# Four held group buffers, two of them loaded from within the projection, and block masks of two 64-column halves

## The chip, the cores and the metric

One core of a Trainium2 chip runs the whole program. The time is device microseconds for one execution. The metric is the median of the runs, and the profile is of one more execution, with its own time.

## The reference

The input x has 4 sequences of 1024 rows and 256 columns. The kernel computes x + s * g. Here s is causal attention of the normalised x with 16 heads of 16, and g is the silu of a mixture of 8 experts, of which two act on each row. The part of it that the change touches is the attention of one sequence:

```python
q = q * cos + rotate_half(q) * sin
k = k * cos + rotate_half(k) * sin
scores = einsum('bhqd,bhkd->bhqk', q, k) * scale
scores = where(k_pos > q_pos, -inf, scores)
attn = softmax(scores)
out = einsum('bhqk,bhkd->bhqd', attn, v)
```

## The kernel before

The program has three stages with a barrier of all engines between them: `project`, `attention`, `experts_and_ending`.

**Projection.** 32 tiles of 128 rows go through a pipeline of steps. For step n, ACT and DVE centre and scale tile n, PE turns it (n-1) and multiplies it by the weights (n-2), DVE does the rotation and ACT copies the values to `vaug` (n-4), ACT and DVE split q and k in halves in `aug` (n-4 and n-5). SP stores `vaug` to `v_d` (L173) and `aug` to `qk_d` (L179). Both have four buffers: ACT waits at L239 and L246 until the store of four tiles before has landed. Tiles 0 to 7 are the first sequence.

**Attention.** A group is four heads of one sequence, so there are 16 groups, and groups 0 to 3 are of the first sequence. Its inputs are kT and qz (L594 and L595, transposes by DMA from `qk_d`) and `vt` (L596, from `v_d`), each with three buffers, `g % 3`. SP loads three groups when attention starts, before anything else. Load g+3 waits until the values of group g are done, which is at unit 5 of group g+1.

A group has 40 units (`UNITS`): a block of 128 keys against 128 to 512 queries, one or two heads each. For unit k, PE computes the scores of group g (L948) in one half of its rows, and beside it, in the other half, the products for row maxima of a later unit (L929): `maximum_beside` gives unit k+18 of group g+1, or from k = 22 on of group g+2. The first use of a buffer of group g+2 is thus unit 22 of group g. ACT takes the exponential of the scores to `probs` (L723), DVE takes the maxima (L736), and both give the bank back. The order of the six banks is fixed in `RING_ORDER`. PE multiplies `probs` by `vt` in 20 chunks (L986) at the units of `CHUNK_AT`. DVE joins the maxima (L743), PE turns them, DVE copies them (L753, L755) and SP writes them to rows of qz (L602).

**Masks.** 24 units touch the diagonal, eight of them with two heads. There, two more products (L931 and L933 for maxima, L950 and L952 for scores) add -2^120 over the block of 128 columns: one product of 64 rows over 128 columns, one over 64. Each has its own 64 x 128 weights.

**The start of attention.** DVE runs a chain of routing steps for the experts (`route`, L819 on). After each it takes one thing from `first_rows`: the 40 maxima of group 0, its join and copy, and 18 maxima of group 1. PE computes these with `maxima_ahead`, after `ones_set`, `load[0]` and `zeroed` (POOL's memsets of the fourth part of `vt`, L633). After the 14th routing step DVE waits for `exped`, an exponential of ACT (L700). ACT does it after four weight pieces (`SIZED_FIRST`): `size(m)` waits for piece m of the experts' weights, takes its absolute value (L692) and fetches piece m+3 (L687). `EARLY` = 16 pieces go before the first scores, then two in a group, at units 12 and 32, to 24. POOL adds them, and DVE takes their maxima in group 6 and makes the scales at the start of group 7.

Of the kernel before, what the change touches and what calls it, by code (L numbers as in the profile page):

```python
# [5 lines left out]
F32 = mybir.dt.float32  # L6
# [17 lines left out]
QG = 3 * D + E  # L24

# [33 lines left out]

def project(nc, bank, x, wqg, rope_cos, rope_sin, ident_h, ident32_h, masks_h, qk_d, v_d, ident, ident_f, masks, xall, xhl, logits,  # L60
            pow2, ranks_h, small_h, rank_f, small, token_ids, xhl_id):

    with ExitStack() as ctx:
# [48 lines left out]
        FIRST = 8  # L112

# [26 lines left out]
        def _(sp):  # L140
# [23 lines left out]
            def step(n, u):  # L164
# [9 lines left out]
                v = (u - REST) % 4  # L174
                if live(tq):

                    sp.wait_ge(s["qk_lo"], tq.times(1, 1))
                    passed(tq)
                    sp.dma_start(qk_d[bass.ds(row_q, P), :].rearrange("t (a x) -> t a x", a=2),  # L179
                                 aug[:, v, 0:2 * AUG_PITCH].rearrange("p (a x) -> p a x", a=2)[:, :, 0:H * 4 * HD]).then_inc(s["qk_out%d" % v], 16)  # L180
# [196 lines left out]
GROUPS = 16  # L377
GH = 4
# [115 lines left out]
EARLY = 16  # L494
# [7 lines left out]
def attention(nc, psum, qk_d, v_d, o_d, ident, ident_f, masks, pow2, w_all, xg_d, wts, escale, xhl, logits, rank_f, small, gates,  # L502
              slot_of, expert_of, xhl_id):


    with ExitStack() as ctx:
# [7 lines left out]
        kT = [sb(f"kT{n}", [P, 2, S], F16) for n in range(3)]  # L514
        qz = [sb(f"qz{n}", [P, 2, S], F16) for n in range(3)]
        vt = [sb(f"vt{n}", [P, NB, (GH - 1) * VCOLS + 32], F32) for n in range(3)]
# [36 lines left out]
        load = [sem(f"load{n}") for n in range(3)]  # L553
        rows_in = [sem(f"rows_in{n}") for n in range(3)]
# [36 lines left out]
        def _(sp):  # L591
            def start(g):
                at, rows_of = g % 4 * GH, slice(g // 4 * S, g // 4 * S + S)
                sp.dma_start_transpose(kT[g % 3][:], qk_d[rows_of, H * 64 + at * 64:H * 64 + (at + GH) * 64]).then_inc(load[g % 3], 16)  # L594
                sp.dma_start_transpose(qz[g % 3][:], qk_d[rows_of, at * 64:(at + GH) * 64]).then_inc(load[g % 3], 16)  # L595
                sp.dma_start(vt[g % 3][:, :, 0:GH * VCOLS], v_d[rows_of, at * VCOLS:(at + GH) * VCOLS].rearrange("(n p) d -> p n d", p=P)).then_inc(load[g % 3], 16)  # L596

            def rows(g):

                sp.wait_ge(rows_copied, g + 1)  # L600
                for part in range(2):
                    sp.dma_start(qz[g % 3][48 + part:P:64, :, :], max_rows[part * GH * NB:(part + 1) * GH * NB, :]).then_inc(rows_in[g % 3], 16)  # L602
# [5 lines left out]
            for g in range(3):  # L608
                start(g)
            rows(0)  # L610
            for g in range(GROUPS):
                if g + 1 < GROUPS:
                    rows(g + 1)
                if g >= 1:
                    store(g - 1)
                if g + 3 < GROUPS:

                    sp.wait_ge(v_done, max(VALUES_TAKEN[g, n] for n in range(NV)))
                    start(g + 3)
# [5 lines left out]
        def _(pool):  # L625
# [6 lines left out]
            for n in range(3):  # L632
                pool.memset(vt[n][:, :, GH * VCOLS:], 0.0).then_inc(zeroed, 1)  # L633
# [95 lines left out]
        def _(dve):  # L729
# [16 lines left out]
            def copy_rows(g):  # L746
                n = g + 1
                if g >= 1:

                    dve.wait_ge(rows_in[(g - 1) % 3], 32 * ((g - 1) // 3 + 1))  # L750
# [164 lines left out]
        def _(pe):  # L915
            STEPS = [(n, step) for n in range(2) for step in range(3)]

            def maxima(g, p, n, step):

                j, c, heads = MAXIMA[p]  # L920
                i, ps, b, (lo, hi) = NB - 1 - j, bank[SLOT["M", g, p]], g % 3, part_columns(j, c)
# [8 lines left out]
                elif step == 1:  # L930
                    m = pe.matmul(ps[:, end - P:end], masks[r, 0], masks[r, 2], start=False, stop=False)  # L931
                else:
                    m = pe.matmul(ps[:, end - P // 2:end], masks[r, 1], masks[r, 3, P // 2:P], start=False, stop=True)  # L933
# [3 lines left out]
            def scores(g, k, n, step):  # L937

                part, j, c, heads = UNITS[k]
                ps, b, (lo, hi) = bank[SLOT["S", g, k]], g % 3, part_columns(j, c)  # L940
# [8 lines left out]
                elif step == 1:  # L949
                    m = pe.matmul(ps[:, at:at + P], masks[r, 1], masks[r, 5], start=False, stop=False)  # L950
                else:
                    m = pe.matmul(ps[:, at:at + P // 2], masks[r, 0], masks[r, 4, 0:P // 2], start=False, stop=True)  # L952
# [23 lines left out]
            def values(g, chunk):  # L976
# [8 lines left out]
                for h in range(GH):  # L985
                    m = pe.matmul(pv[c][32 * h:32 * h + 32, lo:hi], vt[g % 3][:, j, h * VCOLS:h * VCOLS + 32], probs[(NV * g + part) % PROBS][:, h, lo:hi],  # L986
# [18 lines left out]
            pe.wait_ge(zeroed, 4)  # L1005
# [9 lines left out]
            for g in range(GROUPS):  # L1015
                for k in range(NU):
                    beside = maximum_beside(g, k)
                    slot_free(("S", g, k))
                    if k == 0:

                        pe.wait_ge(rows_in[g % 3], 32 * (g // 3 + 1))
                    if beside:
                        slot_free(("M", *beside))
                        if beside[1] == 0:

                            pe.wait_ge(load[beside[0] % 3], 48 * (beside[0] // 3 + 1))
# [340 lines left out]
def moe_attention_kernel(nc, x, wqkvg, w1t, w3t, w2t, woutt, rope_cos, rope_sin, ident16, ident32, mask_values, ranks_f, small, token_ids, spare_rows, out):  # L1367
# [7 lines left out]
    with ExitStack() as ctx:  # L1375
        def sb(name, shape, dt):
# [13 lines left out]
        bank = [psum[:, n, :] for n in range(8)]  # L1390
        experts_w = (w1t, w3t, w2t)
        project(nc, bank, x, wqkvg, rope_cos, rope_sin, ident16, ident32, mask_values, qk_d, v_d, ident, ident_f, masks,
                xall, xhl, logits, pow2, ranks_f, small, rank_f, small_sb, token_ids, xhl_id)
        attention(nc, psum, qk_d, v_d, o_d, ident, ident_f, masks, pow2, w_all, xg_d, experts_w, escale, xhl, logits,
                  rank_f, small_sb, gates, slot_of, expert_of, xhl_id)
# [3 lines left out]
def constants():  # L1399
# [6 lines left out]
    masks = np.zeros((2, P // 2, 6, P), np.float32)  # L1406
    for half in range(2):
        at = r[half * P // 2:(half + 1) * P // 2]
        masks[:, :, half] = np.where(r[None] == at[:, None], 2.0 ** 60, 0)
        masks[:, :, 2 + half] = np.where(r[None] > at[:, None], -2.0 ** 60, 0)  # L1410
        masks[:, :, 4 + half] = np.where(r[None] < at[:, None], -2.0 ** 60, 0)
# [36 lines left out]
```

## Time and profile before

| | us |
|---|---|
| median of 3 runs | 1005.18 (1004.93 to 1007.92) |
| profiled execution | 1007.03 |
| its span | 1005.0 |
| PE busy | 859.0 (85%) |
| DVE busy | 677.2 (67%) |
| ACT busy | 656.4 (65%) |
| POOL busy | 350.1 (35%) |
| mean granted clock of PE | 0.94 |

The stages by their times in the span: projection to 128.8, attention to 634.7, the rest to 1005.0. In a row of a timeline a queue's name with q (SPq) is an issue of a DMA, and the number after the start is its duration. The bracket at the end of a row tells how long the engine had been idle before it, and what released it.

### The profile page before, as it was taken

To read this page: it belongs to the slowest core of one execution; us is meant where nothing else is said; L and a number is where in the kernel's file an instruction comes from. 1 tells how busy PE (TensorE), PEld (TensorE's weight loads), DVE (VectorE), ACT (ScalarE), POOL (GpSimd) and SP (SyncE) were. 2 spreads that over 40 slices of the span, in tenths; PEclk is the share of its full clock that TensorE was granted. 3 is DMA by queue.
4 is the path that set the end of the run, shared out by engine and by line. 5 is a ranking of instruction groups with operands and counts; after the bars stand their busy time and mean duration, and the time that the engine had idled before them with its cause. 6 is when DMAs were issued, how large, how long until landed. Compare 5 with 4: busy or idle time off the path is not lost. (4 is left out here: it accounts for less than half of the span.)

```text
span 1005.0 us, 27010 instructions
## 1 busy us (share of the span) xinstructions
PE 859.0 (85%) x9802; PEld 546.4 (54%) x9803; DVE 677.2 (67%) x1355; ACT 656.4 (65%) x1185; POOL 350.1 (35%) x310
## 2 busy tenths in 40 slices
PE   1788604697899999999999999698999999999994
PEld 0355302243344444344444443587888888888883
DVE  5899909987799999899999950233343333433348
ACT  2699723497799988889899998333344344444465
POOL 1000000657789501799899100022222222222200
PEclk9899855599899999999999998799999999999997
DMA  9266699646843323555665300575423222232186
GB/s 246 97 236 239 250 207 236 226 130 175 204 109 67 66 67 80 106 151 150 146 149 129 66 14 12 108 208 150 115 63 73 63 68 68 63 72 64 48 278 240
DMA packets 220956, 131.58 MB, mean 131 GB/s; under 512 B 166848, under 2 KB 200128, under 8 KB 220864
## 3 DMA queue, kind: packets, MB, share of 16 engines
q1 hardware_dynamic: 201344, 84.63, 34.1%
q0 software_dynamic: 10944, 33.08, 10.0%
q10 hardware_dynamic: 8576, 12.58, 4.4%
q8 instruction: 65, 1.06, 0.5%
q14 instruction: 27, 0.22, 0.1%
HBM read 52.89 MB, written 50.11 MB: 102 GB/s over the span
## 5 line engine op out<-in xcount | busy, mean ns | idle before, releaser
L723 ACT ACTIVATE probs<-psum,scales 128x512 f32<-128x512 f32 (+2 forms) x640 | 368.3, 665 | 58.6 <-PE psum L952 36.9
L736 DVE TENSOR_REDUCE row_max<-psum 128x1 f32<-128x512 f32 (+3 forms) x640 | 369.2, 632 | 52.4 <-PE psum L933 42.5
L929 PE MATMUL psum<-kT,qz 64*128 64x512 f16 (+3 forms) x768 | 222.0, 348 | 50.4 <-DMA vt<-v_d 33.6
L948 PE MATMUL psum<-qz,kT 64*128 64x512 f16 (+3 forms) x768 | 220.0, 334 | 22.6 <-DMA vt<-v_d 10.7
L1320 PE MATMUL psum<-xgT,w_all 128*128 128x256 f16 x1872 | 213.2, 274 | 11.9 <-DMA xgT<-xg_d 7.6
L1320 PEld LDWEIGHTS psum<-xgT,w_all 128*128 x1872 | 183.6, 98 | 35.4 <-issue 13.3
L986 PE MATMUL psum<-probs,vt 128*32 128x256 f32 (+1 forms) x2560 | 195.1, 378 | 1.1 <-ACT probs L723 1.1
L1194 POOL DMA_INDIRECT y_d<-ysb,row_of x78 | 75.0, 961 | 326.7 <-issue 178.6
L948 PEld LDWEIGHTS psum<-qz,kT 64*128 64x128 f16 x768 | 68.6, 94 | 162.1 <-ACT probs L723 100.7
L1265 DVE SCALAR_TENSOR_TENSOR hf<-psum,escale,sil 128x512 f32<-128x512 f32 x78 | 58.6, 751 | 115.9 <-ACT sil L1208 113.9
L1214 ACT ACTIVATE hh<-hf 128x512 f16<-128x512 f32 x78 | 49.1, 629 | 93.5 <-DVE hf L1265 91.6
L1334 PE MATMUL psum<-w_all,hh 128*128 x624 | 108.6, 273 | 1.1 <-issue 0.5
L1208 ACT ACTIVATE sil<-psum,escale 128x512 f32<-128x512 f32 x78 | 53.5, 686 | 80.6 <-PE psum L1320 80.5
L931 PE MATMUL psum<-masks 64*128 64x128 bf16 x512 | 101.6, 227 | 0.0
L950 PE MATMUL psum<-masks 64*128 64x128 bf16 x512 | 100.9, 218 | 0.0
L929 PEld LDWEIGHTS psum<-kT,qz 64*128 64x128 f16 x768 | 69.1, 95 | 58.2 <-issue 34.4
L933 PE MATMUL psum<-masks 64*128 64x64 bf16 x512 | 91.7, 197 | 0.0
L952 PE MATMUL psum<-masks 64*128 64x64 bf16 x512 | 91.4, 190 | 0.0
L1267 DVE TENSOR_TENSOR hl<-hf,hh 128x512 f16<-128x512 f32 x78 | 54.0, 692 | 55.5 <-ACT hh L1214 55.5
L644 POOL DMA_INDIRECT xg_d<-w_all,slot_of x64 | 62.0, 969 | 67.8 <-DVE slot_of L867 48.6
L1334 PE MATMUL psum<-w_all,hl 128*128 x312 | 85.0, 273 | 0.0
L986 PEld LDWEIGHTS psum<-probs,vt 128*32 128x32 f32 x2560 | 51.0, 109 | 52.3 <-issue 22.2
(160 smaller groups left out, 1257.6 us busy)
## 6 DMA issues: line engine op xcount, KB each, us to landing
qk_d<-aug SPq DMA_DIRECT2D x32, 512.0 KB, 3.1
w_all<-y_d SPq DMA_DIRECT2D x32, 256.0 KB, 6.0
v_d<-vaug SPq DMA_DIRECT2D x32, 136.0 KB, 2.9
vt<-v_d SPq DMA_DIRECT2D x16, 272.0 KB, 4.2
w_all<-in_x SPq DMA_DIRECT2D x4, 1024.0 KB, 8.3
stage<-in_w1t ACTq DMA_DIRECT2D x8, 512.0 KB, 5.3
stage<-in_w3t ACTq DMA_DIRECT2D x8, 512.0 KB
stage<-in_w2t ACTq DMA_DIRECT2D x8, 512.0 KB, 5.4
```

What stands on the lines that cost most here:

```text
L723: act.activation(to, unit_view(SLOT["S", g, k], heads, hi - lo), ACT.Exp, scale=score_scale).then_inc(s_taken, 1)
L736: dve.tensor_reduce(row_max[:, 1 - c, place(heads[0]):place(heads[-1]) + 1, i], view, AX, ALU.max).then_inc(m_taken, 1)
L929: m = pe.matmul(ps[:, n * w:end], qz[b][r, h // 2, i * P:(i + 1) * P], kT[b][r, h // 2, k0:k0 + w], start=True, stop=not masked)
L931: m = pe.matmul(ps[:, end - P:end], masks[r, 0], masks[r, 2], start=False, stop=False)
L933: m = pe.matmul(ps[:, end - P // 2:end], masks[r, 1], masks[r, 3, P // 2:P], start=False, stop=True)
L948: m = pe.matmul(ps[:, at:at + w], kT[b][r, h // 2, j * P:(j + 1) * P], qz[b][r, h // 2, lo:hi], start=True, stop=not masked)
L950: m = pe.matmul(ps[:, at:at + P], masks[r, 1], masks[r, 5], start=False, stop=False)
L952: m = pe.matmul(ps[:, at:at + P // 2], masks[r, 0], masks[r, 4, 0:P // 2], start=False, stop=True)
L986: m = pe.matmul(pv[c][32 * h:32 * h + 32, lo:hi], vt[g % 3][:, j, h * VCOLS:h * VCOLS + 32], probs[(NV * g + part) % PROBS][:, h, lo:hi], ...
L1194: pool.indirect_dma_start(out=y_d, out_offset=bass.IndirectOffsetOnAxis(ap=row_of[:, u, r:r + 1], axis=0), in_=ysb[:, u, r], in_offset=Non ...
L1320: m = pe.matmul(ps[:, c % 2 * B2:(c % 2 + 1) * B2], w_all[:, e, part, at:at + P], xgT[:, b, xo + k, :], start=k_ == 0, stop=k_ == 5)
L1334: m = pe.matmul(ps_y[u][:, r], hx[:, u, c, r * P:(r + 1) * P], w_all[:, e, part, 2048 + c * D:2048 + (c + 1) * D], start=k_ == 0, stop=k_ ...
```

## The change

The buffers kT, qz and vt and their semaphores `load` are four each and are made before `project` and released after `attention`. `load_group` issues a group's three loads. SP calls it for groups 0 and 1 from within the projection, at steps 16 and 24, between the store of `vaug` (tile n-4) and the store of `aug` (tile n-5), after waits for the stores of tiles 0 to 7. At the start of attention SP loads groups 2 and 3, and later group g+4 where it loaded g+3. POOL clears the end of four `vt` instead of three. `EARLY` is 14. The two mask products of a block cover 64 columns each, with other constants, and the number of products and of weight loads stays. All `% 3` of these buffers become `% HELD`; most of those lines and the arguments handed through are left out here.

```diff
+GROUPS = 16
+GH = 4
+HELD = 4
...
+def load_group(sp, g, qk_d, v_d, kT, qz, vt, load):
+    at, b, rows_of = g % 4 * GH, g % HELD, slice(g // 4 * S, g // 4 * S + S)
+    sp.dma_start_transpose(kT[b][:], qk_d[rows_of, H * 64 + at * 64:H * 64 + (at + GH) * 64]).then_inc(load[b], 16)
+    sp.dma_start_transpose(qz[b][:], qk_d[rows_of, at * 64:(at + GH) * 64]).then_inc(load[b], 16)
+    sp.dma_start(vt[b][:, :, 0:GH * VCOLS], v_d[rows_of, at * VCOLS:(at + GH) * VCOLS].rearrange("(n p) d -> p n d", p=P)).then_inc(load[b], 16)
-            pow2, ranks_h, small_h, rank_f, small, token_ids, xhl_id):
+            pow2, ranks_h, small_h, rank_f, small, token_ids, xhl_id, kT, qz, vt, load):
...
+        LOADS_AT = (16, 24)
...
+                if n.at in LOADS_AT:
+                    for m in range(4):
+                        sp.wait_ge(s["v_out%d" % m], 16 * (S // P // 4))
+                        sp.wait_ge(s["qk_out%d" % m], 16 * (S // P // 4))
+                    load_group(sp, LOADS_AT.index(n.at), qk_d, v_d, kT, qz, vt, load)
...
-EARLY = 16
+EARLY = 14
...
-        kT = [sb(f"kT{n}", [P, 2, S], F16) for n in range(3)]
-        qz = [sb(f"qz{n}", [P, 2, S], F16) for n in range(3)]
-        vt = [sb(f"vt{n}", [P, NB, (GH - 1) * VCOLS + 32], F32) for n in range(3)]
...
-            def start(g):
-                at, rows_of = g % 4 * GH, slice(g // 4 * S, g // 4 * S + S)
-                sp.dma_start_transpose(kT[g % 3][:], qk_d[rows_of, H * 64 + at * 64:H * 64 + (at + GH) * 64]).then_inc(load[g % 3], 16)
-                sp.dma_start_transpose(qz[g % 3][:], qk_d[rows_of, at * 64:(at + GH) * 64]).then_inc(load[g % 3], 16)
-                sp.dma_start(vt[g % 3][:, :, 0:GH * VCOLS], v_d[rows_of, at * VCOLS:(at + GH) * VCOLS].rearrange("(n p) d -> p n d", p=P)).then_inc(load[g % 3], 16)
-            for g in range(3):
-                start(g)
+            for g in range(2, HELD):
+                load_group(sp, g, qk_d, v_d, kT, qz, vt, load)
-                if g + 3 < GROUPS:
+                if g + HELD < GROUPS:
-                    start(g + 3)
+                    load_group(sp, g + HELD, qk_d, v_d, kT, qz, vt, load)
...
-            for n in range(3):
+            for n in range(HELD):
...
-                i, ps, b, (lo, hi) = NB - 1 - j, bank[SLOT["M", g, p]], g % 3, part_columns(j, c)
+                i, ps, b, (lo, hi) = NB - 1 - j, bank[SLOT["M", g, p]], g % HELD, part_columns(j, c)
...
-                    m = pe.matmul(ps[:, end - P:end], masks[r, 0], masks[r, 2], start=False, stop=False)
+                    m = pe.matmul(ps[:, end - P:end - P // 2], masks[r, 0], masks[r, 4, 0:P // 2], start=False, stop=False)
-                    m = pe.matmul(ps[:, end - P // 2:end], masks[r, 1], masks[r, 3, P // 2:P], start=False, stop=True)
+                    m = pe.matmul(ps[:, end - P // 2:end], masks[r, 2], masks[r, 4, P // 2:P], start=False, stop=True)
-                ps, b, (lo, hi) = bank[SLOT["S", g, k]], g % 3, part_columns(j, c)
+                ps, b, (lo, hi) = bank[SLOT["S", g, k]], g % HELD, part_columns(j, c)
...
-                    m = pe.matmul(ps[:, at:at + P], masks[r, 1], masks[r, 5], start=False, stop=False)
+                    m = pe.matmul(ps[:, at:at + P // 2], masks[r, 3], masks[r, 5, 0:P // 2], start=False, stop=False)
-                    m = pe.matmul(ps[:, at:at + P // 2], masks[r, 0], masks[r, 4, 0:P // 2], start=False, stop=True)
+                    m = pe.matmul(ps[:, at + P // 2:at + P], masks[r, 1], masks[r, 5, P // 2:P], start=False, stop=True)
...
-                        pe.wait_ge(rows_in[g % 3], 32 * (g // 3 + 1))
+                        pe.wait_ge(rows_in[g % HELD], 32 * (g // HELD + 1))
-                            pe.wait_ge(load[beside[0] % 3], 48 * (beside[0] // 3 + 1))
+                            pe.wait_ge(load[beside[0] % HELD], 48 * (beside[0] // HELD + 1))
...
+        held = ctx.enter_context(ExitStack())
+        def hold(name, shape, dt):
+            return [held.enter_context(nc.sbuf_tensor(f"{name}{n}", shape, dt)) for n in range(HELD)]
+        kT, qz, vt = hold("kT", [P, 2, S], F16), hold("qz", [P, 2, S], F16), hold("vt", [P, S // P, (GH - 1) * VCOLS + 32], F32)
+        load = [held.enter_context(nc.semaphore(f"load{n}")) for n in range(HELD)]
-                xall, xhl, logits, pow2, ranks_f, small, rank_f, small_sb, token_ids, xhl_id)
+                xall, xhl, logits, pow2, ranks_f, small, rank_f, small_sb, token_ids, xhl_id, kT, qz, vt, load)
-                  rank_f, small_sb, gates, slot_of, expert_of, xhl_id)
+                  rank_f, small_sb, gates, slot_of, expert_of, xhl_id, kT, qz, vt, load)
+        held.close()
...
-    masks = np.zeros((2, P // 2, 6, P), np.float32)
-    for half in range(2):
-        at = r[half * P // 2:(half + 1) * P // 2]
-        masks[:, :, half] = np.where(r[None] == at[:, None], 2.0 ** 60, 0)
-        masks[:, :, 2 + half] = np.where(r[None] > at[:, None], -2.0 ** 60, 0)
-        masks[:, :, 4 + half] = np.where(r[None] < at[:, None], -2.0 ** 60, 0)
+    half, k = P // 2, np.arange(P // 2)[:, None]
+    low, high = r[None, 0:half], r[None, half:P]
+    rows = [r[None] == k, r[None] == half + k, np.where(k == 0, r[None] < half, r[None] == half - 1 + k), np.where(k == 0, r[None] >= half, r[None] == k)]
+    columns = [low > k, (k == 0) | (high > half - 1 + k), (k == 0) | (low < k), high < half + k]
+    masks = np.concatenate([2.0 ** 60 * np.stack(rows, 1), -2.0 ** 60 * np.stack(columns, 1).reshape(half, 2, P)], axis=1)
+    masks = np.tile(masks.astype(np.float32), (2, 1, 1))

```

## Rows read from the trace of the kernel before

**Rows 1.** Timeline of PE where attention starts: start, us, line, operation, idle before it and releaser.
```profile
151.49 0.29 PE L929 MATMUL psum<-kT,qz 64*128 64x128 f16 x2 [33.64 <-DMA vt<-v_d]
```

**Rows 2.** Timeline of SP's queue (issues) at both ends of attention.
```profile
128.81 3.82 SPq L594 DMA_TRANSPOSE kT<-qk_d  x1
...
140.11 0.58 SPq L596 DMA_DIRECT2D vt<-v_d  x1
...
156.79 0.58 SPq L596 DMA_DIRECT2D vt<-v_d  x1
...
634.74 0.35 SPq L1143 DMA_DIRECT2D spare<-in_spare_rows  x1
```

**Rows 3.** Timeline of DVE at the start of attention.
```profile
152.21 0.43 DVE L736 TENSOR_REDUCE row_max<-psum 128x2 f32<-128x256 f32 x1 [22.15 <-PE psum L933]
...
163.42 0.18 DVE L843 TENSOR_SCALAR per_token<-per_token 128x32 f32<-128x32 f32 x1
```

**Rows 4.** Timeline of ACT in the same stretch.
```profile
145.46 1.06 ACT L692 ACTIVATE w_all<-stage 128x1024 bf16<-128x1024 f32 x1 [4.01 <-DMA stage<-in_w1t]
...
146.95 1.28 ACT L700 ACT_TABLE_LOAD   x1 [0.43 <-ACT w_all L692]
162.99 0.32 ACT L700 ACTIVATE per_token<-per_token,logit_scale 128x32 f32<-128x32 f32 x1 [14.77 <-DVE per_token L840]
...
193.80 0.69 ACT L723 ACTIVATE probs<-psum,scales 128x512 f32<-128x512 f32 x1 [9.06 <-PE psum L952]
```

**Rows 5.** Timeline of POOL in the same stretch.
```profile
129.63 0.48 POOL L633 MEMSET vt<- 128x120 f32 x3
```

**Rows 6.** Windows per group: length, busy PE PEld DVE ACT POOL, PEclk, DMA, GB/s.
```profile
224.48:257.42 32.94, 27.37 (x395) 11.88 (x395) 25.21 (x48) 25.50 (x45) 23.21 (x25) 0.95 0.64 173
...
290.27:316.42 26.15, 25.53 (x395) 11.64 (x395) 24.82 (x48) 25.17 (x45) 26.00 (x14) 1.00 0.35 64
...
342.00:367.57 25.57, 25.27 (x395) 11.66 (x395) 24.70 (x48) 23.72 (x43) 0.00 (x0) 1.00 0.30 65
...
396.71:425.80 29.09, 26.94 (x395) 11.86 (x395) 25.10 (x48) 23.73 (x43) 18.10 (x13) 0.94 0.63 144
...
477.95:504.44 26.49, 25.45 (x395) 11.51 (x395) 24.94 (x48) 23.83 (x43) 23.08 (x16) 1.00 0.60 136
```

**Rows 7.** Idle of the score line L948 by releaser, from that line's own view.
```profile
  DMA vt<-v_d: 10.7, 4
```

**Rows 8.** Window in the projection, columns as in group 6.
```profile
50.00:75.00 25.00, 21.33 (x148) 12.62 (x145) 24.98 (x45) 24.75 (x63) 0.00 (x0) 1.00 0.63 233
```

**Rows 9.** Timeline of SP and ACT in the projection.
```profile
94.87 0.54 SPq L179 DMA_DIRECT2D qk_d<-aug  x1
...
94.94 0.64 ACT L248 ACTIVATE aug<-qk 128x512 f16<-128x512 f32 x1
```

**Rows 10.** Page, DMA issues: count, size, median us to landing.
```profile
qk_d<-aug SPq DMA_DIRECT2D x32, 512.0 KB, 3.1
```

**Rows 11.** The issues of line 594, min/median/max in ns.
```profile
L594 SPq DMA_TRANSPOSE kT<-qk_d x16: 1312/1992/9867, 128.8 to 555.6; - x16
```

**Rows 12.** Window over the load of one quiet group, columns as in group 6.
```profile
343.00:350.00 7.00, 7.00 (x103) 3.16 (x102) 6.65 (x15) 6.07 (x12) 0.00 (x0) 1.00 0.91 192
```

**Rows 13.** Timeline of PE, a masked unit and the start of the next.
```profile
231.86 0.22 PE L950 MATMUL psum<-masks 64*128 64x128 bf16 x1
...
231.92 0.19 PE L952 MATMUL psum<-masks 64*128 64x64 bf16 x1
...
231.95 0.27 PE L948 MATMUL psum<-qz,kT 64*128 64x256 f16 x1
```

**Rows 14.** Timelines of ACT and DVE in an undisturbed group.
```profile
537.62 7.21 ACT L723 ACTIVATE probs<-psum,scales 128x512 f32<-128x512 f32 x12 [0.39 <-PE psum L952]
...
544.72 11.90 DVE L736 TENSOR_REDUCE row_max<-psum 128x1 f32<-128x512 f32 x20
```

**Rows 15.** Window in the projection after an idle of PE, columns as in group 6.
```profile
46.00:48.00 2.00, 2.00 (x10) 1.16 (x9) 1.07 (x2) 1.72 (x6) 0.00 (x0) 0.50 0.36 137
```

More of the change, by code:

```diff
@@ L374, in _ @@
             pipeline(pe, step)
-GROUPS = 16
-GH = 4
 NB = S // P
@@ L502, in attention @@
 def attention(nc, psum, qk_d, v_d, o_d, ident, ident_f, masks, pow2, w_all, xg_d, wts, escale, xhl, logits, rank_f, small, gates,
-              slot_of, expert_of, xhl_id):
+              slot_of, expert_of, xhl_id, kT, qz, vt, load):
     with ExitStack() as ctx:
@@ L550, in attention @@
         logit_scale = sb("logit_scale", [P, 1], F32)
-        load = [sem(f"load{n}") for n in range(3)]
-        rows_in = [sem(f"rows_in{n}") for n in range(3)]
+        rows_in = [sem(f"rows_in{n}") for n in range(HELD)]
         o_out = [sem(f"o_out{n}") for n in range(3)]
@@ L601, in rows @@
                 for part in range(2):
-                    sp.dma_start(qz[g % 3][48 + part:P:64, :, :], max_rows[part * GH * NB:(part + 1) * GH * NB, :]).then_inc(rows_in[g % 3], 16)
+                    sp.dma_start(qz[g % HELD][48 + part:P:64, :, :], max_rows[part * GH * NB:(part + 1) * GH * NB, :]).then_inc(rows_in[g % HELD], 16)
             def store(g):
@@ L748, in copy_rows @@
                 if g >= 1:
-                    dve.wait_ge(rows_in[(g - 1) % 3], 32 * ((g - 1) // 3 + 1))
+                    dve.wait_ge(rows_in[(g - 1) % HELD], 32 * ((g - 1) // HELD + 1))
                 dve.wait_ge(turned, n)
@@ L985, in values @@
                 for h in range(GH):
-                    m = pe.matmul(pv[c][32 * h:32 * h + 32, lo:hi], vt[g % 3][:, j, h * VCOLS:h * VCOLS + 32], probs[(NV * g + part) % PROBS][:, h, lo:hi],
+                    m = pe.matmul(pv[c][32 * h:32 * h + 32, lo:hi], vt[g % HELD][:, j, h * VCOLS:h * VCOLS + 32], probs[(NV * g + part) % PROBS][:, h, lo:hi],
                                   start=first, stop=(j == 4 * c + 3))
@@ L1004, in _ @@
             pe.wait_ge(load[0], 48)
-            pe.wait_ge(zeroed, 4)
+            pe.wait_ge(zeroed, 1 + HELD)
             maxima_ahead(0, 0, RANKS_AT)
```

## The prediction, made before the result was known

> **What bounds the kernel now.** I read first who ended PE's longest idle times, then the timelines of all queues around the place where the projection hands over to attention, then one window per group of heads.
>
> The hand-over first. PE stands still for 33.64 us until the first group's `vt` has landed, and starts at 151.49 [rows 1]. Attention's queues open at 128.8, when SP issues the first load; the loads are the first thing SP does there, and nothing else holds PE that long [rows 2]. From 152.21 on it is DVE that sets the pace: a chain of routing steps with one row maximum after each, back to back; after 14 such maxima it has to have the exponential of ACT, and goes on at 163.42 without a pause [rows 3]. ACT had that exponential's function table loaded long before: its fourth weight piece ended at about 146.5, the table load at 148.23, and then it waited 14.77 us for DVE's operand [rows 4].
>
> Then the sixteen groups. An undisturbed group takes 25.57 us, with DVE busy 24.70, ACT 23.72 and PE 25.27 [rows 6]. PE's figure overlaps itself, so three engines are within a few per cent of each other and no single one is the bound. Some groups are longer: 32.94 (two such, the other 32.85 and not shown), 26.15, 29.09 and 26.49 us [rows 6]. PE's score line waited four times for a `vt` load, 10.7 us in all [rows 7], and the long groups are the ones with a granted clock below 1.00, or lie next to such a wait [rows 6]. With three buffers a load may start only when group g's values are done, in g+1 at unit 5, and is wanted at unit 22 of the same group: 17 of 40 units, 10.9 us.
>
> From 634.74 on the experts' stage runs [rows 2]; the change doesn't touch it, and I take its 370.3 us (1005.0 - 634.7) as they are.
>
> **The change part by part.** The sum is made on the profiled span of 1005.0 us; that execution took 1007.03, the median of the runs is 1005.18, so I take the difference off the median.
>
> *Load of group 0 out of the gap.* PE then waits only for POOL's memsets, of which a fourth of `vt` is added: the three start at 129.63 and take 0.48 together, so they end about 130.3 [rows 5]. PE starts at 130.3 instead of 151.5: 21.2 us earlier, if the barrier stays at 128.8.
>
> *What is late next.* DVE reaches its wait for ACT's exponential at 163.42 - 21.2 = 142.2. But ACT first takes four weight pieces, the fourth of which ended about 146.5, and the table load ends at 148.23; with the 0.32 of the exponential that is 148.6 [rows 4]. Those pieces come over the same DMA engines at the same time as before, beside two groups' transposes where there were three. So DVE stands 148.6 - 142.2 = 6.4 us, and PE behind it, since it has only six banks to fill. This wait takes back 6.4 of the 21.2: 14.8 stay. Bounds: 0 (the piece comes early enough) and 8. I take 6.4, from the rows of the same pieces at the same times.
>
> *Fewer early weight pieces (EARLY 16 to 14).* ACT waited 9.06 us for the first scores after its twelve later pieces [rows 4]; (193.80 - 9.06 - 163.3) / 12 = 1.79 each. After: 148.6 + 10 x 1.79 = 166.5 against first scores at 193.8 - 14.8 = 179.0. Hidden, and would be with 12 too. The two pieces go into group 4. Group 3, which has two and no load wait, took 26.15 against 25.57 [rows 6]: +0.6.
>
> *The first two loads inside the projection.* The eight waits ahead of each are met long before (tiles 0 to 7 at step 16). What counts is what SP has behind them: the store of `qk` of tile 11 (19), and then each later store. A tile takes 2.8 us and DVE is busy 24.98 of 25 us, so each delay that reaches DVE is lost [rows 8]. The slack: SP issues a `qk` store at 94.87, ACT writes the next tile's halves at 94.94, and comes back to this buffer three tiles later, 8.4 us after [rows 9]; landing takes 3.1 [rows 10]. So 5.3 us are free. Issuing a transpose takes 1.99 in the median of 16 and up to 9.87 [rows 11]; with the second, about like it, and 0.6 for `vt`, a load is 4.6. Where the DMA engines were full, the first two of attention took 140.69 - 128.81 = 11.9 and 157.37 - 140.69 = 16.7 [rows 2]. One load is 0.91 x 7 = 6.4 us of work of all 16 DMA engines [rows 12]; the projection leaves 37% of them free [rows 8], and the tile's store queues behind it. With the median, the store goes out 3 us late and lands perhaps 6 us late: about 1 us lost for each load, 2 in all. Bounds: 0, and with the longest issue (16.7 less 5.3) 11.4 each, 23 in all. I take 2, since the store traffic fills only 63%.
>
> The Trainium skill, "DMA: Bandwidth & Descriptors" (Latency and other measured facts), gives a DMA transpose an effective 261 GB/s. An estimate from that page: two transposes of 0.52 MB are 4.0 us, and the sum would have no loss in the projection, 2 us less than mine. The trace has more work than that in such a load (6.4 us with `vt`), so I keep the trace's.
>
> *Four buffers.* The load of g+4 starts where that of g+3 did, and is wanted a whole group later, 36 us instead of 10.9. All four waits go. What they cost is read from the groups: 32.94 and 32.85 fall to the 26.15 of a group with the same two weight pieces, 6.8 + 6.7; 29.09 falls to 25.57, 3.5; 26.49 falls by 0.9: 17.9 us [rows 6]. That is more than the 10.7 of the waits because the clock was at its lower level, 1.2 GHz, for some microseconds after the longer ones. The other long group, with three weight maxima on DVE, stays. Bounds: 10.7 (the waits alone) and 19.
>
> *Masks.* One masked product had 128 + 64 columns, now 64 + 64. In the pair of row halves the 128-column step takes 0.06 us and the 64-column step 0.03 [rows 13]: 0.027 less for each of the 32 masked heads of a group (24 units, eight of them with two heads), 0.87 us a group on PE. Not all of it is on the path. Around units 8 to 23 ACT waits for PE (0.39) after a dense stretch; from unit 26 on DVE runs 20 maxima in 11.90 without a gap, and PE's gain is hidden there [rows 14]. Twelve of the 32 lie where PE leads: 0.33; I take 0.4 for each of 15 groups, 6 us. Bounds: 0 and 0.87 x 16 = 14.
>
> Sum: -21.2 + 6.4 + 0.6 + 2 - 17.9 - 6 = -36.1. 1005.2 - 36.1 = **969 us**.
>
> **The rivals.**
> - *The exponential is in time* (its weight piece lands early because two groups are loaded, not three). For: less traffic. Against: SP issues the same two transposes first. 969 - 6.4 = 963. Chance 0.13.
> - *Masks at full value*, where PE leads everywhere: 969 - 8 = 961. For: PE busy 25.27 of 25.57. Against: DVE's run of 20 [rows 14]. Chance 0.16.
> - *SP held in the projection.* The transposes' issue takes what it takes at its longest: 11.9 and 16.7 less the slack of 5.3 twice, 18 in all [rows 2], and PE falls to its lower clock after each, about 3 us more each: 969 - 2 + 24 = 991. For: the stores keep 63% of the DMA engines busy [rows 8]. Against: those two loads had ACT's weight pieces beside them. Chance 0.12; a half-way case, 977, 0.09.
> - *Nothing of the mask and only the bare waits regained*: 969 + 6 + 7 = 982. Chance 0.05.
> - *Slower*: the projection stays at the low clock. At 46 to 48 us PE had 0.50 of its clock, was busy 2.00 of 2.00 and DVE only 1.07 [rows 15]: PE is the bound there. PE's 21.33 of 25 [rows 8] are 2.4 us a tile; at half the clock 4.8, 2.0 more for each of the 20 tiles from 12 on: 40 us. With the delays above, 991 + 40 = 1031. It decides once the clock doesn't come back between the two loads. Against: it did come back there, since 50 to 75 shows 1.00 [rows 8]. Chance 0.02.
> - *No effect*, the time at the gap moving into the projection whole and the waits staying: about 1003. Against: the two waits themselves [rows 1, 7]. Chance 0.01.
>
> **How the numbers follow.** The forecast (964 to 974) has 0.42. The range takes in masks at full value and the exponential in time in part, and on the other side the half-way case and the bare waits: 957 to 985; outside are the held SP, the slower case, and both gains at once. A difference of 0.3%, 3 us, is about what a measurement of this kernel can tell from none. Faster 0.97, same 0.01, slower 0.02.
>
> **What would show it.** PE's first maximum 1.5 us after attention's first instruction, no row "DMA vt" of more than 1 us; a new wait of DVE for ACT's exponential of about 6 us; groups 1 and 2 at 26.2 and an undisturbed group at 25.1 to 25.2; the projection's end within 2 us of 128.8; `vt` loads issued at two places inside it. I'd be wrong if the barrier moves by more than 5 us, if the undisturbed group stays at 25.57 or falls under 24.8, or if that DVE wait isn't there.

## The result and the profile after

| | before | after |
|---|---|---|
| median of 4 runs each, us | 1006.44 (1004.93 to 1007.92) | 979.41 (978.84 to 981.31) |
| profiled execution, its span | 1007.03, 1005.0 | 978.84, 976.7 |
| PE / DVE / ACT busy, us | 859.0 / 677.2 / 656.4 | 848.1 / 673.6 / 653.3 |
| attention's first instruction | 128.81 | 135.55 |
| first maximum on DVE | 152.21 | 137.77 |
| first scores' exponential on ACT | 193.80 | 183.35 |
| end of attention | 634.74 | 604.73 |

The ratio is 0.9741, with a 95% interval of 0.9705 to 0.9778: 27.0 us faster (28.3 by the spans), where 36.1 were forecast. The time lies inside the range of 957 to 985, but above the 964 to 974 of the forecast itself.

"The barrier" below is attention's first instruction, SP's first load there. The start of attention, from the timelines of SP, PE, DVE and ACT (columns as in groups 1 to 4). These rows answer to [rows 1 to 4]:

```profile
135.55 4.18 SPq L67 DMA_TRANSPOSE kT<-qk_d  x1
```

```profile
137.15 0.29 PE L935 MATMUL psum<-kT,qz 64*128 64x128 f16 x2 [12.11 <-POOL vt L639]
```

```profile
137.77 0.43 DVE L742 TENSOR_REDUCE row_max<-psum 128x2 f32<-128x256 f32 x1 [0.96 <-PE psum L939]
...
153.02 0.18 DVE L849 TENSOR_SCALAR per_token<-per_token 128x32 f32<-128x32 f32 x1 [4.03 <-ACT per_token L706]
```

```profile
149.81 1.06 ACT L698 ACTIVATE w_all<-stage 128x1024 bf16<-128x1024 f32 x1 [3.38 <-DMA stage<-in_w1t]
...
151.30 1.28 ACT L706 ACT_TABLE_LOAD   x1 [0.43 <-ACT w_all L698]
...
183.35 0.69 ACT L729 ACTIVATE probs<-psum,scales 128x512 f32<-128x512 f32 x1 [5.78 <-PE psum L958]
```

PE no longer waits for a load; it starts 1.6 us after SP's first issue, behind POOL's memset. DVE's first maximum is 2.2 us after the barrier, where it was 23.4 behind it [rows 2, 3]. But the barrier itself is 6.7 us later. The new wait of DVE for ACT's exponential is there, 4.03 us. From barrier to first scores it is now 47.80, where it was 64.99.

One window per group, from load issue to load issue (columns as in group 6):

```profile
214.83:241.56 26.73, 25.27 (x395) 11.38 (x393) 24.76 (x48) 25.12 (x45) 18.91 (x21) 1.00 0.71 190
268.34:294.45 26.11, 25.27 (x395) 11.38 (x393) 24.76 (x48) 25.00 (x45) 17.87 (x12) 1.00 0.56 120
294.45:320.24 25.79, 25.02 (x395) 11.36 (x393) 24.66 (x48) 25.06 (x45) 25.79 (x13) 1.00 0.30 64
320.24:345.37 25.13, 24.54 (x395) 11.26 (x395) 24.50 (x48) 23.60 (x43) 14.82 (x8) 1.00 0.31 67
450.73:475.95 25.22, 24.68 (x395) 11.33 (x395) 24.63 (x48) 23.55 (x43) 21.89 (x15) 1.00 0.59 134
```

The first answers to the 32.94 of before (the next was 32.85 and is now 26.78), the second to the 26.15, the fourth to the undisturbed 25.57, and the last to the 26.49 [rows 6]. The third has two weight pieces now and none before. The group of 29.09 takes 25.08. No row of PE in attention ends in a wait for `vt` any more [rows 7]. Here is where the 28.3 us of the spans come from:

| stretch | before | after | difference | forecast |
|---|---|---|---|---|
| projection, to the barrier | 128.81 | 135.55 | +6.7 | +2 |
| barrier to first scores | 64.99 | 47.80 | -17.2 | -14.8 |
| first scores to the end of attention | 440.94 | 421.38 | -19.6 | -23.3 |
| experts' stage | 370.3 | 372.0 | +1.7 | 0 |

The last row has no edit in it. In kernels 1 to 4 below the stage took 371.9 to 372.9 us, in the one execution of before 370.3; whether the 1.7 is chance or goes with the change stays open. The other three rows miss by 4.7, -2.4 and 3.7 us, and each is looked at below. A part of the third moves without an edit: from the store of the 14th group's result to the end of attention it takes 38.9 us before and 38.8 after, 37.3 to 38.9 in kernels 1 to 4, but 35.8 in kernels 6 and 7. Over 10 us there the granted clock is 0.66 in the changed kernel (576 to 586) and 1.00 in kernel 6.

### The profile page after: what moved, and what is told of

Its sections match the earlier page's. It is cut to its first block and busy times, and to the rows that moved or that the text cites. A ratio compares the mean times of both kernels' runs of the same rounds, so it can differ in the third digit from the quotient of the medians.

```text
span 976.7 us, 27019 instructions
## 1 busy us (share of the span) xinstructions
PE 848.1 (87%) x9802; PEld 542.9 (56%) x9803; DVE 673.6 (69%) x1355; ACT 653.3 (67%) x1185; POOL 350.9 (36%) x311
## 5 line engine op out<-in xcount | busy, mean ns | idle before, releaser
L742 DVE TENSOR_REDUCE row_max<-psum 128x1 f32<-128x512 f32 (+3 forms) x640 | 364.8, 629 | 16.0 <-PE psum L939 10.6
L935 PE MATMUL psum<-kT,qz 64*128 64x512 f16 (+3 forms) x768 | 214.1, 347 | 34.0 <-DVE row_max L742 21.8
L954 PE MATMUL psum<-qz,kT 64*128 64x512 f16 (+3 forms) x768 | 211.9, 332 | 14.4 <-ACT probs L729 8.2
L958 PE MATMUL psum<-masks 64*128 64x64 bf16 x512 | 87.3, 191 | 0.2 <-issue 0.2
L937 PE MATMUL psum<-masks 64*128 64x64 bf16 x512 | 87.3, 197 | 0.0
L956 PE MATMUL psum<-masks 64*128 64x64 bf16 x512 | 87.1, 190 | 0.0
L939 PE MATMUL psum<-masks 64*128 64x64 bf16 x512 | 87.1, 196 | 0.0
```

What stands on the lines that cost most here:

```text
L742: dve.tensor_reduce(row_max[:, 1 - c, place(heads[0]):place(heads[-1]) + 1, i], view, AX, ALU.max).then_inc(m_taken, 1)
L935: m = pe.matmul(ps[:, n * w:end], qz[b][r, h // 2, i * P:(i + 1) * P], kT[b][r, h // 2, k0:k0 + w], start=True, stop=not masked)
L937: m = pe.matmul(ps[:, end - P:end - P // 2], masks[r, 0], masks[r, 4, 0:P // 2], start=False, stop=False)
L939: m = pe.matmul(ps[:, end - P // 2:end], masks[r, 2], masks[r, 4, P // 2:P], start=False, stop=True)
L954: m = pe.matmul(ps[:, at:at + w], kT[b][r, h // 2, j * P:(j + 1) * P], qz[b][r, h // 2, lo:hi], start=True, stop=not masked)
L956: m = pe.matmul(ps[:, at:at + P // 2], masks[r, 3], masks[r, 5, 0:P // 2], start=False, stop=False)
```

## The experiments

My theory after reading the two traces: the projection lost its 6.7 us to the *burst*, that is three transfers of a load issued in a row, with the store of `qk` behind them; the buffers gave what the load waits had cost; the masks gave 0.4 to 0.5 us a group; and DVE's 4 us for the exponential are on the path in full. The rivals stand with each run. Each run was timed beside the kernel before on the same chip. The first four shared a median of before of 1004.0, the last four one of 1006.3. Spans and places in them are compared, since most stretches repeat better than a whole time: the windows of groups 1 to 5 are the same within 0.07 us in kernels 1, 2, 5, 6 and 7 and in the changed kernel. Not all do. The changed kernel, kernel 3 and kernel 4 have the same projection, and their barriers are at 135.55, 135.88 and 137.36.

**1. The loads taken out of the projection.** Four buffers and the new masks stay, all four loads are issued at the start of attention.

```diff
-                if n.at in LOADS_AT:
-                    for m in range(4): ...
-                    load_group(sp, LOADS_AT.index(n.at), ...)
...
-            for g in range(2, HELD):
+            for g in range(HELD):
```

> The changed kernel with no load in the projection: SP loads groups 0 to 3 at the start of attention. Theory (the two loads stop the projection for some 3 us each by the late qk stores, and PE's lower clock doubles that): attention's first instruction goes back from 135.55 to about 128.8, ACT's waits for qk stores (6.3 us, 2 times) vanish, DVE's first maximum is at about 152.2 and its 4.0 us wait for the exponential vanishes, first scores at about 193.5 instead of 183.35; 989 us. Rival (the 6.7 us of the barrier come from something else, as the four buffers that are held through the projection): the barrier stays at 135 and the time goes to 996.

Measured: 989.2 us, ratio 0.9847 (0.9822 to 0.9872). The barrier is at 128.80, as in the kernel before, so the held buffers by themselves don't move it, and the early loads cost all of the 6.7, and a little more: at the store of `qk` ahead of the first load the changed kernel is 0.6 us early by chance (69.06, against 69.70 before and 69.72 here). From that store to the 30th it takes 60.16 us, where before takes 52.33 and this kernel 52.31, so the loss is 7.8.

```profile
148.51 0.29 PE L930 MATMUL psum<-kT,qz 64*128 64x128 f16 x2 [30.66 <-DMA vt<-v_d]
```

```profile
149.13 0.42 DVE L737 TENSOR_REDUCE row_max<-psum 128x2 f32<-128x256 f32 x1 [19.07 <-PE psum L934]
```

PE waits 30.66 for the first load, DVE starts at 149.13, and first scores come at 190.65. From first maximum to first scores it is 41.52 here, and 183.35 - 137.77 = 45.58 in the changed kernel. The difference, 4.06, is the changed kernel's 4.03 of DVE idle: here ACT waited for DVE and not DVE for ACT. So the exponential's wait is on the path, all of it. The other kernels say the same: from first maximum to first scores each takes 41.5 or 41.6 us plus its own wait for the exponential, be that 0, 3.3, 3.8, 4.0 or (in kernel 3) 5.55.

**2. The same loads, one transfer at a time.** The six transfers go at six steps, two steps apart, so that no more than one stands ahead of a store of `qk`. `load_group` takes the numbers of the transfers that it is to issue as one more argument; that part of the edit is left out here.

```diff
-        LOADS_AT = (16, 24)
+        LOADS_AT = (16, 18, 20, 22, 24, 26)
...
-                    load_group(sp, LOADS_AT.index(n.at), qk_d, v_d, kT, qz, vt, load)
+                    at = LOADS_AT.index(n.at)
+                    load_group(sp, at // 3, qk_d, v_d, kT, qz, vt, load, (at % 3,))
```

> The changed kernel with the six transfers of the two loads issued at six steps of the projection (16, 18, 20, 22, 24, 26), one each, instead of three at step 16 and three at 24. Theory (what stops the projection is the burst: three issues and 6.4 us of DMA work ahead of one qk store whose slack is 5.3 us): no wait of ACT for a qk store, no lower clock from 80 to 115, barrier at 129 to 130, 974 us. Rival (DMA work as such is lost, wherever it stands): barrier stays at 134 to 136 and the time at 979.

Measured: 973.32 us, ratio 0.9703 (0.9668 to 0.9739), below both kernels in the median, though its interval overlaps that of the change. What is certain is the place: the barrier is at 127.71, 7.84 earlier than in the changed kernel, with the same bytes loaded in the projection. This is the changed kernel around its first load, from the timelines of SP, ACT and DVE, and then a window there:

```profile
69.06 0.55 SPq L197 DMA_DIRECT2D qk_d<-aug  x1
...
70.57 2.08 SPq L67 DMA_TRANSPOSE kT<-qk_d  x1
72.70 2.25 SPq L68 DMA_TRANSPOSE qz<-qk_d  x1
74.99 0.59 SPq L69 DMA_DIRECT2D vt<-v_d  x1
75.62 1.29 SPq L197 DMA_DIRECT2D qk_d<-aug  x1
```

```profile
80.81 0.63 ACT L266 ACTIVATE aug<-qk 128x512 f16<-128x512 f32 x1 [3.17 <-DMA qk_d<-aug]
```

```profile
87.11 0.69 DVE L334 TENSOR_TENSOR by_cos<-psum,cos_sb 128x512 f32<-128x512 f32 x1 [3.03 <-PE psum L390]
```

```profile
84.00:86.00 2.00, 2.00 (x8) 0.97 (x7) 0.08 (x1) 1.90 (x5) 0.00 (x0) 0.50 0.99 373
```

The load holds SP from 70.57 to 75.58. The stores stand 2.80 us apart until then, so the next was due at 71.86; it goes out at 75.62, 3.8 us late. It takes 1.29 us to issue instead of 0.55, and ACT gets the buffer 5.2 us after that start, where landing takes 3.1 [rows 10]: another 2.1 us late. ACT is free for that buffer at 77.64 and gets it at 80.81. PE, which has nothing to do meanwhile, comes back at half its clock: in 84 to 86 it is busy 2.00 of 2.00 and DVE only 0.08, and DVE stands another 3.03 us for it. The Trainium skill, "TensorE: Matmul & The Clock Gate" (Part 1), has the idle engine fall to 1.2 GHz and come back to 2.4 after sustained work, and the row agrees. The second load does nearly the same: its store is 3.7 us late and then takes only 0.65 us to issue, but ACT again waits 5.2 us from its start for the buffer. Here are waits of both kernels from 64 us on, to 131 in the changed one and to the barrier in kernel 2 (engine, line, releaser: us in total, times, longest), the changed one first:

```profile
PE psum L389 <- ACT xT L252: 11.8, 13, 3.6
ACT aug L266 <- DMA qk_d<-aug: 6.3, 2, 3.2
DVE by_cos L334 <- PE psum L390: 5.6, 2, 3.0
...
DVE w_all L341 <- ACT w_all L243: 1.9, 2, 1.0
```

```profile
PEld psum L393 <- ACT xT L256: 10.1, 17, 0.6
PE psum L393 <- ACT xT L256: 6.9, 16, 0.5
ACT aug L270 <- DVE qk L351: 2.4, 4, 1.4
ACT vaug L262 <- PE psum L394: 0.8, 3, 0.4
PEld psum L378 <- DVE w_all L345: 0.5, 1, 0.5
```

With one transfer at a time there is no wait for `qk_d` at all. DVE sets the projection's pace, so its idle time is the loss: 5.6 + 1.9 = 7.5 of the 7.84. The 1.9 is ACT's stall passed on (DVE waits for what ACT scales). The 5.6 is only half the low clock. PE's products for the tile behind the stall take 3.78 us at the first load (83.30 to 87.08) and 3.34 at the second, where the tile ahead of each took 2.15, so the clock cost 1.6 and 1.2 us. The other 2.8 of the 5.6 is PE starting late, behind ACT. In all, then, 4.7 us come straight from ACT's 6.3 of waiting and 2.8 from the clock. And it isn't the DMA traffic as such:

```profile
60.00:100.00 40.00, 33.58 (x230) 19.73 (x227) 40.00 (x73) 39.57 (x102) 0.00 (x0) 1.00 0.95 286
```

Over 40 us of kernel 2 the DMA engines are busy 0.95, and DVE is busy 40.00. What this doesn't separate is the burst in SP's queue from a burst on the shared DMA engines; no run issued the loads from another engine.

**3. Three buffers.** Early loads and masks stay.

```diff
-HELD = 4
+HELD = 3
```

> The changed kernel with three group buffers instead of four (HELD = 3): groups 0 and 1 still loaded in the projection, group 2 at the start of attention, load g+3 where before. Theory (the load waits and the lower clock after them were worth 15.6 us: 26.7, 26.8, 25.1 and 25.2 us of the changed kernel's groups against 32.9, 32.9, 29.1 and 26.5 of before, less 0.5 each of the masks): four rows of PE waiting for vt again, some 10 us in all, granted clock of 0.90 to 0.95 in groups 1 and 2, 995 us. Rival (only the bare waits count): 990. Rival (with groups 0 and 1 loaded early the DMA engines are free and the waits don't come): 980.

Measured: 997.42 us, ratio 0.9914 (0.9883 to 0.9946).

```profile
PE psum L954 <- DMA vt<-v_d: 17.5, 8, 4.4
```

Eight waits for `vt` where the kernel before had four [rows 7]. The groups take 26.7, 33.0, 30.2, 25.8, 25.1, 28.9, 29.0, 29.0, 26.3, 25.8, 27.5 and 27.0. The fourth buffer is worth 18 us by the medians, which were taken at different times (17 by the ratios), and 22 by the ends of attention (626.73 against 604.73), 20.3 of it after first scores. That is over the 15.6 I expected; why eight loads come late here and four did before was not traced.

**4. The masks undone.** The old constants and columns, all else as changed.

```diff
-                    m = pe.matmul(ps[:, end - P:end - P // 2], masks[r, 0], masks[r, 4, 0:P // 2], ...)
+                    m = pe.matmul(ps[:, end - P:end], masks[r, 0], masks[r, 2], ...)
...
-                    m = pe.matmul(ps[:, at:at + P // 2], masks[r, 3], masks[r, 5, 0:P // 2], ...)
+                    m = pe.matmul(ps[:, at:at + P], masks[r, 1], masks[r, 5], ...)
```

> The changed kernel with the mask products and mask constants of before (128 + 64 columns), all else as changed. Theory (a gain only where PE leads): an undisturbed group goes from 25.1 back to about 25.6, 0.5 in each of 15 groups, so about 987 us against 979.4. Rival 1 (PE leads everywhere, full 0.87 a group): undisturbed groups at 25.9 to 26.0 and 993 us. Rival 2 (the shorter groups of the changed kernel come from the fourth buffer, not from the masks): the groups stay at 25.1 and the time at 979 to 980.

Measured: 982.54 us, ratio 0.9765 (0.9735 to 0.9795). That interval overlaps the change's, so the whole times don't tell the masks apart; the group windows do. The same group as the fourth row above, with the old masks:

```profile
322.73:348.29 25.56, 25.26 (x395) 11.64 (x395) 24.69 (x48) 23.70 (x43) 13.40 (x7) 1.00 0.30 65
```

It takes 25.56 against 25.13. Such groups differ by 0.36 to 0.57, groups with weight pieces by 0.30 to 0.37 and the one of 28.95 by 0.19; but one is 0.77 *longer* with the new masks (26.33 against 25.56), since PE pauses 0.9 us there at one issue with no releaser shown. The kernel before had a group of 26.58 in the same place, and I can't say what it is. It comes and goes: with the new masks that group takes 25.70 in kernel 1, 25.22 in kernel 2, 26.32 in kernel 5 and 25.07 in kernels 6 and 7. From barrier to the end of attention it is 473.11 against 469.18: 3.9. Between first scores and the load of group 1 the changed kernel was 0.8 *slower* (31.48 against 30.68, and 30.68 in the kernel before too). There its clock stayed at 0.50 until about 192 us, 8.6 after first scores, where with the old masks it was back by about 188, under 4 after them. No edit explains it. Other kernels with the new masks bear out that it is chance: the stretch is 30.36 in kernels 3, 7 and 8 and 31.4 to 32.0 in kernels 1, 2, 5 and 6.

**5. The transposes made plain.** Is it the transposing transfer that stalls the store? Here the same bytes go to the same buffers by ordinary transfers. Kernels 5 to 8 leave the transposition out, in the loads of q and k and in the experts' stage, so they don't compute what the reference does. Two factors are set to 0 to keep the values finite: that of the row maxima and that of the scores in the exponential. The edit of `qz` is like that of `kT`, and its lines and the others are left out here.

```diff
-    sp.dma_start_transpose(kT[b][:], qk_d[rows_of, ...])
+    sp.dma_start(kT[b][:].rearrange("p a (n c) -> p (a n) c", c=GH * 64),
+                 qk_d[rows_of, ...].rearrange("(n p) c -> p n c", p=P))
```

> The changed kernel with every transposing DMA replaced by a plain DMA of the same bytes to the same tile (kT, qz, and the experts' xgT), and with the factors of the row maxima and of the exponential set to 0 so that all stays finite: the products have their sizes but not their meaning. It is the base for the next three. Theory (the qk store is late because 1.3 MB stand ahead of it, whatever their kind, and plain packets take less DMA time than transposes): ACT waits for a qk store twice, 0.5 to 2 us each, attention's first instruction at 129 to 132; DVE's wait for the exponential shrinks from 4.0 to 0 to 2 us; 965 to 974 us. Rival (the waits need the transposes' own slow issue and work): no wait for a qk store, barrier at 128.

Measured: 973.78 us, ratio 0.9673 (0.9596 to 0.975). Barrier at 133.58; DVE waited 3.76 for the exponential. SP's queue at the first load:

```profile
69.68 0.53 SPq L197 DMA_DIRECT2D qk_d<-aug  x1
70.25 0.61 SPq L186 DMA_DIRECT2D v_d<-vaug  x1
71.16 0.57 SPq L67 DMA_DIRECT2D kT<-qk_d  x1
71.78 0.70 SPq L68 DMA_DIRECT2D qz<-qk_d  x1
72.52 1.19 SPq L69 DMA_DIRECT2D vt<-v_d  x1
73.76 2.50 SPq L197 DMA_DIRECT2D qk_d<-aug  x1
```

The issues of the load are short now, 2.5 us together with the gaps, and the issue of the *store* behind them takes 2.50 where it takes 0.53 in an undisturbed tile. ACT waited 5.0 us in two for `qk_d`, and DVE 4.0 in two for PE, and the barrier is 5.1 us later than with plain transfers in six steps (kernel 8), so most of the loss is still there without a transpose. The rival (it needs the transposes) is wrong. The delay of the first store is even the same: due at 72.48, it goes out 1.3 us late here and frees ACT's buffer at 81.50, 7.7 us after its start, 4.6 more than landing takes; 1.3 + 4.6 is 5.9, and with the transposes it was 3.8 + 2.1. At the second load it is less, with a wait of 1.8 where the transposes had 3.1. So what the two kinds share, the same bytes ahead of the store, explains most of it; how the loss goes with the number of bytes no run measured. The Trainium skill, "DMA: Bandwidth & Descriptors" (Two DMAs through the same engine are not ordered), says that in one queue of one DMA engine descriptors start in order. The late landings of 5.2 and 7.7 us would fit that, but no run here shows the order itself.

The next three start from kernel 5 and are compared with it. Their edits weren't tried with the transposing loads, except for the six steps, which are kernel 2. Their ratios are against the kernel before, and the intervals overlap one another, so here too the places decide and not the whole times. From first scores to the end of attention kernels 5 to 8 take 420.8, 416.7, 415.7 and 420.6 us; 3 of these 5 us are the stretch from the 14th group's store on, which no edit reaches.

**6. The exponential after two weight pieces.**

```diff
-SIZED_FIRST = 4
+SIZED_FIRST = 2
```

> As the kernel with plain loads, with the routing exponential of ACT after two weight pieces instead of four. Theory (DVE's wait for the exponential stands on the path in full): whatever wait DVE has there with plain loads (0 to 4 us) vanishes, and the first scores come earlier by just that much. Rival (something else is late behind it): the first scores move by less than half of it.

Measured: 969.08 us, ratio 0.9647 (0.957 to 0.9723). No wait of DVE for ACT's exponential; first scores come 43.76 us after the barrier, against 47.50: 3.74, which is the 3.76 of that wait. This is the second proof that the wait was on the path, and in the other direction.

**7. One load early, the other at the start of attention.**

```diff
-        LOADS_AT = (16, 24)
+        LOADS_AT = (16,)
...
-            for g in range(2, HELD):
+            for g in range(1, HELD):
```

> As the kernel with plain loads, with group 0 alone loaded in the projection and groups 1, 2 and 3 at the start of attention. Theory (only group 0's load is needed early, and each early load costs the same): half of what plain loads still cost the projection is regained, no wait of PE for vt, first scores no later against attention's first instruction than with two loads early. Rival (a third load beside ACT's weight pieces makes the exponential later): DVE's wait for it is 1 us or more longer than with two.

Measured: 969.33 us, ratio 0.9649 (0.9572 to 0.9725). Barrier at 131.19, 2.4 earlier than in kernel 5, with one wait for `qk_d` (2.6) and one of DVE for PE (2.7). No wait for `vt` appeared: group 1's load has a group's time. DVE's wait for the exponential was no longer either, 3.28. So each early load costs its share of the projection, and the second one earns nothing for it.

**8. Six steps and the early exponential together.**

> As the kernel with plain loads, with the six transfers at six steps of the projection and the exponential after two pieces. Theory (the two costs are apart and add up): no wait of ACT for a qk store, attention's first instruction at 127.7 to 128.5, no wait of DVE for the exponential, first scores earlier than with plain loads by the sum of both. Rival (they share a cause): only one of the two is regained.

Measured: 963.63 us, ratio 0.9561 (0.9477 to 0.9645). Barrier at 128.44, no wait for `qk_d`, none for the exponential. First scores at 172.19, 8.9 us before kernel 5's 181.08: 5.1 from the barrier and 3.75 from the exponential. The two losses are independent, and each goes away with its own edit.

## Why the prediction was right, and where its sum was off

The mechanism held: PE's wait of 33.64 us is gone, the load waits are gone with the clock losses that followed them, and what came next was the wait that the prediction named. One sign that it gave of being wrong did come: the barrier moved by 6.7 us, more than 5. The sum of 36.1 is 7.8 us more than the spans' 28.3, in the terms below. The 7.8 is a net figure: the exponential came out 2.4 us better for a reason that the prediction didn't have, and without that luck the time would be 982, still in the range but near its end.

**The slack of the store (step: "the first two loads inside the projection"), forecast 2, measured 6.7 (7.8 against kernel 2).** The prediction had ACT "come back to this buffer three tiles later, 8.4 us after" the instruction at 94.94, and so a slack of 5.3. That was miscounted. In the trace before, SP's store at 94.87 is the 20th of `qk` and ACT's instruction at 94.94 the 22nd of its kind, so ACT is writing not the next tile but the one after: it is a step of the pipeline further on than SP at that moment. With four buffers it is back after two more tiles, 5.6 us, and with a landing of 3.1 [rows 10] the slack is 2.5 us. (The rotation, the copy to `vaug` and its store belong to tile n-3, not to n-4 as the section on the kernel before has them; the miscount doesn't hang on that, since the halves and the store of `qk` are given there as in the code.)

In the trace after, the sum comes out. The store was due at 71.86 and goes at 75.62, and its landing is 2.1 us longer: 5.9 late. Less a slack of 2.6 (71.86 + 3.1 against ACT's 77.6) that leaves 3.3, and the row shows 3.17. So the delay itself was well judged with "perhaps 6 us late", and the slack was the error. It took the direct loss from about 1 us a load to 2.3. The other part is the clock, 1.6 and 1.2 us. I had priced "about 3 us more each" for it, which no row gave, and only in the rival of the held SP; the forecast had none of it, though it belongs behind a stall of that length. So the loss lies between the forecast's 2 and the 10 of the half-way case.

**The exponential (step "what is late next"), forecast 6.4, measured 4.03.** The wait is real and on the path (kernels 1 and 6). The size rested on the pieces coming at the same times as before. Against the barrier, the fourth came 149.81 - 135.55 = 14.3 us after it, where it had been 16.65 [rows 2, 4]. These 2.4 us are what the wait is shorter by, and what this stretch came out better by. The rival (the piece is in time) was right by about a third, but its reason isn't borne out. In kernel 1, with four groups loaded at the start, the function table behind that piece is loaded 15.2 us after the barrier, in the changed kernel, with two, 15.8, in kernel 3, with only one, 17.1, and before, with three, 18.1. What sets it stays open, and that it came early was luck.

**The four load waits, forecast 17.9, measured 16.0.** Those windows fell by 6.2, 6.1, 4.0 and 1.3 us, 17.6 together, of which 0.4 each is the masks'. What is missing is in groups 1 and 2: their sum is 26.15 less 0.4 for the masks, 25.75, and they measured 26.73 and 26.78. I had compared them with the group of 26.15 as one "with the same two weight pieces". But a piece can also issue the fetch of a later one on ACT's queue (0.37 us), and by the timelines the group of 26.15 had no fetch left, while groups 1 and 2 had two; before, the waits for loads had covered them. The windows of after lie in one order: no piece 25.1, two pieces 25.8, with one fetch 26.1, with two fetches 26.7. Group 3 has one fetch now and missed by 0.4 for it. Together that is 2.4 us. With the old masks (kernel 4) the order is the same, 25.6, 26.2, 26.5 and 27.1. That the fetches are the cause is read from this order; no run varied their number alone. The moved pair of pieces came out at 25.79 - 25.13 = 0.66, where I said 0.6. That the waits cost more than their own 10.7 us agrees with kernel 3, whose waits were 17.5 and which took 20.3 longer after first scores.

**The masks, forecast 6, measured 3.9.** The rival of the full 0.87 is wrong: a group would be at 24.7. The size of a plain group was right, 0.36 to 0.57 against 0.4, which agrees with the rule that the gain counts only where PE leads. But groups with pieces gain less, the pause of one group took 0.8 back, and the late clock of group 0 another 0.8; neither has a known cause. These last are most of what is left of the third row's miss of 3.7, and as they come and go between kernels, the masks' own worth is nearer to the 6 than the 3.9 says: with the group of 25.07 and the 30.36 of other kernels it would be 3.9 + 1.3 + 1.1 = 6.3, an estimate.

**The other rivals.** The projection did not stay at the low clock; it came back after each stall within about 4 us. No load went unhidden as a whole, so "no effect" is out as well. The limit of 5 us for the barrier marked the right place.

## What to carry to other kernels

Before giving a ring of buffers a slack, count in the trace which tile each of the two instructions belongs to; one tile was the difference between a slack of 5.3 and one of 2.5 us, and with it between about 1 us a load and 3.9. A load put into a queue that also carries the stores of a tight ring is better cut into its transfers and spread over tiles: here that won back the whole 7.8 us. When an engine that has paced a stage is let go earlier, read what it waits for next, and whether that has to stand behind work it doesn't need, as this exponential did behind four weight pieces.

## What the runs showed of the hardware

Three transfers of one load ahead of a store in SP's queue made the store's buffer come free 5.9 us late at the first load, with transposing and with plain transfers alike, while over 40 us at a DMA share of 0.95 the same transfers one at a time cost DVE nothing. Which part the issue has in it varies: the store's own took 1.29, 0.65 and 2.50 us, where it otherwise takes 0.53 to 0.55. Two stalls of ACT, 6.3 us together, cost DVE 4.7 directly and 2.8 by PE's clock, which was at 0.50, or went down to it within 1 us, when PE came back from some 3.5 us of waiting. Two pieces cost a group 0.7 us; where one of them issued a fetch the group took another 0.3, and where both did 0.6 more. The Trainium skill, "DMA: Bandwidth & Descriptors" (Issuing engines are not separate DMA queues), calls the issuing time usually small beside the transfer. That is so here too (0.37 us beside some 6 to landing), but in a loop where ACT is busy 25 of 26 us it seems to be on the path.
